# Constant multiplies into an unread bank ahead of eight waits of TensorE

### Which function is being tuned?

```python
x = x + tanh(g_xattn[0]) * L0_xattn(layernorm(x), fside, ctx)   # stage a: int8 "expert" with weights per batch
x = x + tanh(g_ffn[0])   * L0_ffn(layernorm(x), w_up, w_down)   # stage b: Hadamard, ternary weights
x = x + tanh(g_xattn[1]) * L1_xattn(layernorm(x), ctx, Wq, ...) # stage c: channel attention
x = x + tanh(g_ffn[1])   * L1_ffn(layernorm(x), ...)            # router, 32 experts, top 4, shared expert

# L0_xattn, per batch: fside is the gate-up weight, ctx the down weight
def smooth_quant_linear(x, w):
    s = sqrt(max(amax(|x|, axis=0), EPS) / max(amax(|w|, axis=0), EPS))   # per column
    xs, ws = x / s, w * s
    x_scale, w_scale = amax(|xs|, -1) / 127, amax(|ws|, -1) / 127         # per row
    return round(xs / x_scale) @ round(ws / w_scale).T * x_scale * w_scale.T
h = smooth_quant_linear(xe, fside); gate, up = split(h, 2)
out = smooth_quant_linear(silu(gate) * up, ctx)
```

### What does the change do?

A helper multiplies two slices of the constant table, read as bf16 (128 by 128 stationary, 512 columns moving), into bank 5, which nothing reads before a later matmul overwrites it. It is called ahead of eight waits of batch 0, with 20, 16, 6, 20, 14, 10, 18 and 22 multiplies, 126 in all. Nothing else differs.

```diff
+            def keep_clock(n):
+                for i in range(n):
+                    pe.matmul(bank[5], tab[:, 0:P // 2].bitcast(BF16), tab[:, 0:2 * P].bitcast(BF16),
+                              start=(i == 0), stop=(i == n - 1))
+
             def stage_a():
                 for b in range(BATCH):
+                    if b == 0:
+                        keep_clock(20)
                     pe.wait_ge(a_fside_in, 16 * (b + 1))
...
+                    if b == 0:
+                        keep_clock(16)
                     pe.wait_ge(a_xn, TPB * (b + 1))
...
+                    if b == 0:
+                        keep_clock(6)
                     pe.wait_ge(q_s, 2 * b + 1)
...
+                    if b == 0:
+                        keep_clock(20)
                     for t in range(2 * TPB):
                         pe.wait_ge(q_magic, 16 * b + t + 1)
...
+                    if b == 0:
+                        keep_clock(14)
                     pe.wait_ge(a_act, b + 1)
...
+                    if b == 0:
+                        keep_clock(10)
                     pe.wait_ge(q_s, 2 * b + 2)
...
+                    if b == 0:
+                        keep_clock(18)
                     for u in range(TPB):
                         pe.wait_ge(q_magic, 16 * b + 8 + 2 * u + 2)
...
             def rows_in(b, t):
+                if b == 0 and t == 0:
+                    keep_clock(22)
                 pe.wait_ge(b_xn, TPB * b + t + 1)
```

### What does the profiler show before the change?

The page is one execution under the profiler, slowest core; times in us unless marked ns, Lnnn a source line. Parts: engine busy times, 40 slices in busy tenths (PEclk is TensorE's granted clock), DMA queues, the critical chain, the costliest instruction groups (busy, mean ns, idle before and its releaser), DMA issues.

```text
span 1257.7 us, 16350 instructions
## 1 busy us (share of the span) xinstructions
PE 1118.8 (89%) x6436; PEld 668.6 (53%) x6436; DVE 802.2 (64%) x1411; ACT 588.7 (47%) x887; POOL 165.2 (13%) x163
## 2 busy tenths in 40 slices
PE   3548989789889778999999997999999999999993
PEld 2325455445454244444444445777777777775441
DVE  4587887988988954441531214767767777773765
ACT  3845665884777653530210213555555555552210
POOL 0000010000000000000067500000000000001775
PEclk8669889899899898999999998999999999999997
DMA  8150140026004217660045524999999999994776
GB/s 324 54 182 19 34 151 17 34 80 238 18 1 149 70 40 186 195 283 1 1 168 207 212 53 157 284 286 311 306 301 317 297 272 275 285 221 160 217 225 210
DMA packets 181388, 215.03 MB, mean 171 GB/s; under 512 B 90816, under 2 KB 126272, under 8 KB 180800
## 3 DMA queue, kind: packets, MB, share of 16 engines
q1 hardware_dynamic: 171072, 180.43, 48.3%
q0 software_dynamic: 10240, 33.56, 8.3%
HBM read 125.62 MB, written 67.37 MB: 153 GB/s over the span
## 4 chain that ended last, share of the span: by engine, by line
PE 68%; DVE 13%; DMA 5%; ACT 5%; DVEq 3%; POOL 2%; issue 2%; SPq 1%; ACTq 0%; POOLq 0%
PE banks L1379 20%; PE banks L1334 13%; PE banks L1391 10%; PE banks L1359 7%; PE banks L1168 4%; DMA rows_mem<-expert_rows,small_u 3%; PE banks L1302 3%; POOL rows_mem L680 2%; PE banks L1143 2%; DVE small L1466 2%; PE banks L1190 2%; ACT arena L713 1%; PE banks L1038 1%; DVE X L1951 1%; DVE small L1430 1%
## 5 line engine op out<-in xcount | busy, mean ns | idle before, releaser
L1379 PE MATMUL banks<-rows_mem,arena 128*128 128x256 f16 (+1 forms) x2304 | 259.7, 274 | 6.5 <-DVE arena L1914 5.6
L1379 PEld LDWEIGHTS banks<-rows_mem,arena 128*128 128x128 f16 (+1 forms) x2304 | 235.7, 107 | 33.0 <-issue 7.1
L1334 PE MATMUL banks<-rowsT_mem,arena 128*128 128x512 f16 x924 | 203.9, 381 | 0.5 <-DVE arena L1770 0.5
L1334 PEld LDWEIGHTS banks<-rowsT_mem,arena 128*128 128x128 f16 x924 | 90.7, 98 | 111.2 <-issue 2.9
L680 POOL DMA_INDIRECT rows_mem<-expert_rows,small_u x64 | 71.9, 1124 | 463.1 <-DMA expert_rows<-arena 443.9
L1391 PE MATMUL banks<-arena 128*128 128x512 f16 (+1 forms) x576 | 129.7, 379 | 0.4 <-DVE arena L1934 0.4
L1359 PE MATMUL banks<-arena 128*128 128x512 f16 x528 | 114.8, 379 | 1.4 <-DVE arena L1775 1.4
L949 ACT ACTIVATE arena<-banks 128x512 f32<-128x512 f32 x44 | 26.2, 596 | 172.2 <-PE banks L1334 172.2
L1391 PEld LDWEIGHTS banks<-arena 128*128 128x128 f16 (+1 forms) x576 | 56.2, 98 | 61.9 <-issue 0.8
L1770 DVE SCALAR_TENSOR_TENSOR arena<-banks,arena 128x512 f32<-128x512 f32 x44 | 30.4, 691 | 90.8 <-ACT arena L949 89.7
L1006 ACT ACTIVATE arena<-banks 128x256 f32<-128x256 f32 (+1 forms) x96 | 36.7, 382 | 108.7 <-PE banks L1379 106.9
(11 more groups left out here) (200 smaller groups left out, 1558.4 us busy)
## 6 DMA issues: line engine op xcount, KB each, us to landing
dispatched_rows<-arena SPq DMA_DIRECT2D x4, 4096.0 KB, 15.8
expert_rows<-arena SPq DMA_DIRECT2D x32, 512.0 KB, 5.8
rows_mem<-in_L_ffn_w_gate_dram SPq DMA_DIRECT2D x16, 704.0 KB, 6.2
rows_mem<-in_L_ffn_w_up_dram SPq DMA_DIRECT2D x16, 704.0 KB, 7.6
arena<-in_L_ffn_w_gate_dram SPq DMA_DIRECT2D x16, 704.0 KB, 5.7
arena<-in_L_ffn_w_up_dram SPq DMA_DIRECT2D x16, 704.0 KB, 7.5
shared_pairs<-arena SPq DMA_DIRECT2D x3, 2816.0 KB, 23.7
rows_mem<-in_L_ffn_w_down_dram SPq DMA_DIRECT2D x16, 512.0 KB, 4.9
```

Source lines behind the costliest of these rows:

```text
L1334: last = pe.matmul(bank[gate_bank(b, c) + w], wt[:, wp, j, c * P:(c + 1) * P], XRT[:, b, xp, j, :], start=(n == 0 and j == 0), stop=(n == ...
L1379: last = pe.matmul(bank[2 + c][0:fn, w * CAP:(w + 1) * CAP], wt[:, wp, j, f0:f0 + fn], erT[s][:, xp, j, :], start=(n == 0 and j == 0), sto ...
```

### How long did it take before?

| what | value |
|---|---|
| median of three runs | 1255.74 us (1255.27 to 1258.39) |
| the profiled execution's own time | 1259.52 us |
| span of its profile | 1257.7 us |
| mean granted TensorE clock | 0.945 |
| TensorE busy | 1118.8 us (89%), 6436 matmuls |
| DVE, ACT busy | 802.2 us (64%), 588.7 us (47%) |
| TensorE busy from 0 to 90 us | 39.5 us |

### Did it help?

The kernel needs nearly the same time, 0.25% less.

The changed kernel takes 1253.69 us (median of 20 runs, 1250.07 to 1256.72) against 1256.34 us for the kernel before (20 runs, 1252.69 to 1260.01): ratio 0.9975, 95% interval 0.9966 to 0.9985, about 3.1 us. The mean granted clock of the 20 runs is 0.959.

The account below looks back on a forecast made before the run. For the first 92 us a chain of DVE, ACT and TensorE steps was taken to set the time, TensorE mostly waiting. Gains at its restarts summed to 3.75 us, giving 1252.0 us, range 1247.5 to 1256.5 us.

Parts of the forecast that it names:

- sum of 3.75 us: Total gain forecast over the steps behind batch 0's waits, giving 1252.0 us.
- The main cause: In the first 92 us, multiplies in TensorE's waits keep its clock up; gain only where the chain waits for TensorE.
- The calls fit: In batch 0's waits: 20 multiplies take 4.5 us of 7.43 us, 22 take 5 us of 7.71 us, at full clock.
- overrunning by about 4 us: Multiplies stay at the low clock and overrun the waits at 9.7, 27 and 62.9 us: 1259.5 us; slower had chance 0.09.
- Columns at 20 us: At 20.04 us: a transpose 0.13 us instead of 0.22 us, then DVE's reduction sets the pace; gain about 1.0 us.
- Spread of the column scales over the partitions: At 27.08 us: gain of 0.45 us.
- First integer tile: At 36.32 us: gain of 0.3 us at most, as ACT is busy through the eight tiles.
- Two waits, at 53.7 and 59.4 us: No gain: DVE is in a 1.2 us weight step when the transposes there end.
- Second products with the smaller tiles before them: Products at 75.67 us with the transposes before them: 2 us if the clock holds through six thin microseconds, 1.0 us taken.
- Rows of the next stage: At 88.95 us: gain of 1.0 us.
- Carried to the end: After the first 92 us, one dependent chain with TensorE nearly full keeps the whole gain, to 1252.0 us.

### Why the prediction came out right in time and only in part in its steps

Forecast was 1252.0 us, from a sum of 3.75 us, with a range of 1247.5 to 1256.5 us; measured were 1253.69 us and a ratio of 0.9975 (0.9966 to 0.9985), a gain of 3.1 us. Of the three outcomes, faster by over 0.3% had the highest chance, 0.48; the measured 0.25% falls within 0.3%, which had 0.43.

**The main cause** is the one named: dense columns in TensorE's waits keep its clock at the 2.4 GHz level for the short steps behind them. With the same 126 multiplies at the same places but 8 columns instead of 512 the kernel took 1256.35 us against 1256.06 us for the kernel before, ratio 1.0 (0.9991 to 1.0009), the rows of the next stage were met at a granted clock of 0.50, and the mean granted clock over its runs was 0.946 instead of 0.959.

Two stretches of the kernel before, on which the second point below rests (granted clock 1.00, then 0.58):

```profile
55.70:57.70 2.00, 0.00 (x1) 0.00 (x1) 1.91 (x3) 2.00 (x3) 0.00 (x0) 1.00 0.00 0
57.70:59.40 1.70, 1.70 (x8) 1.33 (x8) 1.68 (x2) 1.70 (x2) 0.00 (x0) 0.58 0.00 0
```

- **The calls fit.** Predicted was that the multiplies end before their waits do, with overrunning by about 4 us as the strongest way to lose. Right: the first 20 took 5.89 us and not 8.5 us, and the engine was idle again, for 0.3 to 4.07 us, at the end of each wait.
- **Columns at 20 us (the transposes of the normed rows), predicted 1.0 us: missed, 0.15 us.** The step that failed is that a call which fits also leaves the clock up. The second call ended 4.07 us before the restart and the clock fell to 0.50 as the transposes began. The prediction took its support from the kernel before: idle from 53.7 us on, TensorE stood at 1.00 to 57.7 us. It stopped one stretch short, as the next one, with the eight transposes of the restart, has a clock of 0.58. Those eight took 1.74 us and not the 1.09 us of full clock, after 4.05 us of idle time. With 30 multiplies instead of 16 the engine was idle for 0.97 us, and the step from the transposes to the spread took 5.86 us instead of 6.89 us: the term of 1.0 us was of the right size for a call of another length.
- **Spread of the column scales over the partitions, predicted 0.45 us: 0.31 us, and not by the calls.** From the spread to the first integer tile it took 9.24 us before and 8.93 us after, but also 8.93 to 8.94 us in three kernels with no dense call there.
- **First integer tile, predicted 0.3 us at most: nothing.** The tile's transposes took 0.66 us instead of 1.12 us, but ACT, busy with a weight step meanwhile, began the second tile 1.94 us after the first before (35.45 to 37.39 us) and 1.93 us after it with the change (34.80 to 36.73 us).
- **Two waits, at 53.7 and 59.4 us, predicted to give nothing as DVE was busy, gave a little.** Behind them the steps shortened by 0.19 us (5.16 to 4.97 us) and 0.18 us (6.48 to 6.30 us). The second of these appears in every trace with dense calls there and in none without; the first came in one trace without them too (4.97 us).
- **Second products with the smaller tiles before them, predicted 1.0 us: 0.77 us in the profile (10.83 to 10.06 us), mostly chance.** Two other traces with the same call had 10.69 and 10.67 us; three other kernels without a dense one had 10.59 to 10.89 us.
- **Rows of the next stage, predicted 1.0 us: 1.17 us in the profile (13.64 to 12.47 us), but not in every execution.** The call of 22 left the engine idle for 2.87 us. In three other traces with that call the clock fell before the rows, or as they came, and the step from the second batch's columns to the first rotation product took 13.50, 13.60 and 13.60 us. With 30 multiplies and 1.15 us of idle time it took 12.48 us.
- **A gain that was not in the sum.** Between the first tile and the second columns the change's profile saved 0.72 us (21.38 to 20.66 us), because the clock rose at 47 us instead of 51 us. Kernels without a dense call before those products had anything from 20.84 to 21.74 us there, so this is put down to the place of a rise.
- **Carried to the end.** Right, as far as one execution of each can show it: the first rotation product came 3.69 us earlier (93.81 to 90.12 us), and a small step of GpSimd in stage c 3.86 us earlier (472.51 to 468.65 us). Against the kernel with 8 columns per call, whose instructions lie at the same places, and counted from ScalarE's first table load, the change was 2.60 us ahead at the first rotation product (74.93 against 77.53 us) and 3.0 us at the end of the span.

So it is luck that the sum of 3.75 us lies so near the measured 3.1 us: of its terms the columns gave 0.15 us of 1.0 us and the first tile nothing, the spread and the second products were mostly chance in the single profile, and the rows depend on the execution; gains that were not in the sum filled the gap. The steps that came back in the traces with dense calls (0.15 to 0.34 us at the columns with 16 multiplies ahead of them, 0.2 us and 0.18 us at the two small waits) make only 0.5 to 0.7 us. The rest of the 3.1 us is put down to steps that find the clock up in some executions and not in others, which the traces show but don't count: how often each of them holds was not measured.

### What carries over to other kernels?

Dummy work that keeps TensorE's clock up is sized by the idle time that it leaves before the restart, not by whether it fits into the wait: here up to 1.8 us of idle time behind dense multiplies kept the clock every time, 2.9 us in one trace of four and 3.5 us in both that had it, while 3.7 and 4.1 us lost it. A short step alone doesn't hold it: behind the first integer tile, 0.66 us of work, it had fallen after 1.28 us. It pays only where TensorE is what the next step waits for; behind an engine that is busy anyway, as ACT was at the integer tiles, a faster restart gives nothing. An effect of a few microseconds wants a control with the same instructions in the same places, since one profile moves by a microsecond with the place of the clock's changes, and 22 multiplies of 8 columns, with the eight transposes behind them as slow as 1.97 us, were worth about 2 us (ratio 0.9984, 0.9972 to 0.9995).

### What did the runs show that was not expected?

- **The clock's changes don't stand at fixed places of the program.** The same call, with the same 2.87 to 2.88 us of idle time behind it, met a clock of 1.00 in one trace and a fallen one in three. The Trainium skill, "TensorE: Matmul & The Clock Gate", Part 1, says that the window over which the clock's monitor watches TensorE is free-running and "doesn't reset when your kernel starts". The traces agree, with both outcomes behind the same idle time.
- **The 8-column multiplies left the clock down.** 22 multiplies of 8 columns with their weight loads took 0.69 us, and the clock was 0.50 at the rows 7.09 us after them.
- **Early in the span the granted clock can read 1.00 while the instructions run at the low level.** In the kernel with 8 columns per call it reads 1.00 at 9.6 us, yet 16 transposes took 3.87 us (0.24 us each), where the change's took 1.09 us for eight (0.14 us each). There the instruction times have to be read and not the column.
- **A break that no wait explains moves with the code.** In the run of 192 short multiplies at 530 us TensorE of the kernel before stood for 2.68 us after 168 of them. With the change the break comes after 171, with 14 multiplies more than the change after 157, with 20 fewer after 191: it moves by exactly the number added or left out. With 104 fewer it comes after 147, as it would with one break every 128 multiplies and their weight loads, 256 instructions. The Trainium skill, "Runtime: NRT & Kernel Launch", Instruction fetch mechanics, says that instructions are refilled in blocks of 256 and that crossing a boundary is mostly hidden. The moving place agrees with blocks; hidden it is not here, with 0.72 to 2.68 us of standing. The clock fell behind the break in the six kernels where it took 2.10 us or more and stayed up in the two where it took 0.72 and 0.88 us.
